# A DLRM tower on one core: gram batches spread between the one-hot picks, tables split early, and VectorE in a static order

## The edit

Four one-hot buffers instead of three; the ids lie in a ring of six turns instead of two whole chunks. The order of events changes: tables of turn u+1 are split among the picks of turn u; in even slots the gram batches are merged evenly with the picks, where they all came first; in odd slots the MLP's layers are placed around the picks. VectorE now walks the event list too, and builds the one-hot that is four picks ahead at each pick. In the sync engine's program the ids of a chunk's first two turns are loaded behind the bounce of the even slot, and those of the last two in the odd slot. The MLP pass of the last-but-one span moves behind the last gram, and the last scratch writes are shared with ScalarE's queue.

```diff
-RING = 3
+RING = 4
+ID_SLOTS = 6
 def filler(t):
     gram = [("gram", t - 1, b) for b in range(GRAM_BATCHES)]
...
-    c = t // 2
-    first = ODD_PICKS if t > 2 else SECOND_PICKS
-    return gram + [("pick", c, n) for n in range(first, PICKS)]
+    if t % 2 == 0:
+        first = ODD_PICKS if t > 2 else SECOND_PICKS
+        picks = [("pick", t // 2, n) for n in range(first, PICKS)]
+        return picks[:1] + merge(gram, picks[1:])
...
+    split = [("pairs", q, k) for k in range(PAIR_TILES)]
+    return picks[:1] + split + gram + one + picks[1:3] + two + picks[3:] + three
 def schedule():
...
+    out = [("table", n) for n in turn_tables(0)]
     for u in range(NU):
-        if u < NT:
-            out += [("table", n) for n in turn_tables(u)]
         out.append(("unit", 0, u))
         if u < NT:
-            out += [("pick", 0, n) for n in range(PICK_END[u - 1] if u else 0, PICK_END[u])]
+            picks = [("pick", 0, n) for n in range(PICK_END[u - 1] if u else 0, PICK_END[u])]
+            tables = [("table", n) for n in turn_tables(u + 1)] if u + 1 < NT else []
+            out += picks[:2] + tables + picks[2:]
+    out.append(("weights",))
...
-    out += [("gram", TILES - 1, b) for b in range(GRAM_BATCHES)]
-    out += [("mlp", LAST_Q + 1, m) for m in MLP_ITEMS]
+    out += [("gram", TILES - 1, b) for b in range(GRAM_BATCHES)] + [("write",)]
+    for q in range(LAST_Q, LAST_Q + 2):
+        out += [("pairs", q, k) for k in range(PAIR_TILES)] + sum(layers(q), [])
+def one_hots_at(event):
+    if event[0] != "pick":
+        return []
+    i = PICKS * event[1] + event[2] + RING
+    return [i] if i < PICKS * CHUNKS else []
         def _(sp):
             def load_ids(c, turn):
-                if c >= 2 and turn == 0:
-                    sp.wait_ge(one_hot_ready, PICKS * (c - 1))
+                n = NT * c + turn
+                if n >= ID_SLOTS:
+                    before, of = divmod(n - ID_SLOTS, NT)
+                    sp.wait_ge(one_hot_ready, PICKS * before + PICK_END[of])
...
-            for turn in range(NT):
-                load_ids(1, turn)
+            for n in range(NT, ID_SLOTS):
+                load_ids(*divmod(n, NT))
...
                 if t % 2:
-                    if (t + 3) // 2 < CHUNKS:
-                        for turn in range(NT):
-                            load_ids((t + 3) // 2, turn)
+                    if t < TILES - 1:
+                        load_ids((t + 1) // 2, NT - 2)
+                        load_ids((t + 1) // 2, NT - 1)
...
                 else:
                     bounce(t // 2 - 1)
                     if t >= 4:
                         store(t // 2 - 2)
+                    if t // 2 + 1 < CHUNKS:
+                        load_ids(t // 2 + 1, 0)
+                        load_ids(t // 2 + 1, 1)
+            bounce_tile(1)
             store(LAST_Q)
-            bounce_tile(1)
             store(LAST_Q + 1)
...
         def _(dve):
...
-            build_one_hots(1)
-            for c in range(2, CHUNKS):
-                split_pairs(c - 2)
-                build_one_hots(c)
-            for q in range(CHUNKS - 2, len(SPANS)):
-                split_pairs(q)
+            for i in range(RING):
+                build_one_hot(i)
+            for event in events:
+                for i in one_hots_at(event):
+                    build_one_hot(i)
+                if event[0] == "table":
+                    split_table(event[1])
+                elif event[0] == "weights":
+                    split_weights()
+                elif event[0] == "pairs":
+                    split_pairs(*event[1:])
```

More of the change, by code:

```diff
@@ L70 @@
 ODD_PICKS, SECOND_PICKS = 5, 20
+L1_ITEMS = [(acc, k) for acc, k in MLP_ITEMS if acc < H1_TILES]
+L2_ITEMS = [(acc, k) for acc, k in MLP_ITEMS if H1_TILES <= acc < ACCS - 1]
+L3_ITEMS = [(acc, k) for acc, k in MLP_ITEMS if acc == ACCS - 1]
 def merge(*lists):
@@ L86, in columns @@
     kind, which = event[0], event[1:]
+    if kind == "pairs":
+        return 0
     if kind == "gram":
@@ L92, in columns, with layers @@
     return (3 if acc < H1_TILES and k > 0 else 4) * SPANS[q][1]
+def layers(q):
+    return [[("mlp", q, m) for m in of_layer] for of_layer in (L1_ITEMS, L2_ITEMS, L3_ITEMS)]
 def filler(t):
     gram = [("gram", t - 1, b) for b in range(GRAM_BATCHES)]
[L98 to L105, removed]
-    c = t // 2
-    first = ODD_PICKS if t > 2 else SECOND_PICKS
-    return gram + [("pick", c, n) for n in range(first, PICKS)]
+    if t % 2 == 0:
+        first = ODD_PICKS if t > 2 else SECOND_PICKS
+        picks = [("pick", t // 2, n) for n in range(first, PICKS)]
+        return picks[:1] + merge(gram, picks[1:])
+    c = (t + 1) // 2
+    first = ODD_PICKS if t > 1 else SECOND_PICKS
+    picks = [("pick", c, n) for n in range(first)] if c < CHUNKS else []
+    if t == 1:
+        return picks[:2] + gram + picks[2:]
+    q = (t - 3) // 2
+    one, two, three = layers(q)
+    split = [("pairs", q, k) for k in range(PAIR_TILES)]
+    return picks[:1] + split + gram + one + picks[1:3] + two + picks[3:] + three
 def schedule():
-    out = []
+    out = [("table", n) for n in turn_tables(0)]
     for u in range(NU):
-        if u < NT:
-            out += [("table", n) for n in turn_tables(u)]
         out.append(("unit", 0, u))
         if u < NT:
-            out += [("pick", 0, n) for n in range(PICK_END[u - 1] if u else 0, PICK_END[u])]
+            picks = [("pick", 0, n) for n in range(PICK_END[u - 1] if u else 0, PICK_END[u])]
+            tables = [("table", n) for n in turn_tables(u + 1)] if u + 1 < NT else []
+            out += picks[:2] + tables + picks[2:]
+    out.append(("weights",))
     for t in range(1, TILES):
@@ L160, in build @@
         row_sb = sb("row_sb", [P, len(PART_KINDS), max(PART_KINDS)])
-        ids_sb = sb("ids_sb", [P, 2, len(PICKED), CHUNK], I32)
+        ids_sb = sb("ids_sb", [P, ID_SLOTS, 2 * CHUNK], I32)
         one_hot = sb("one_hot", [P, RING, 2 * CHUNK], F32R)
@@ L201, in build @@
         index_in = [sem(f"index_in{i}") for i in range(2)]
-        ids_in = [[sem(f"ids_in{i}_{k}") for k in range(NT)] for i in range(2)]
+        ids_in = [sem(f"ids_in{i}") for i in range(ID_SLOTS)]
         table_in = [sem(f"table_in{n}") for n in range(len(PICKED))]
@@ L210, in build @@
         one_hot_ready, one_hot_used, turn_taken = sem("one_hot_ready"), sem("one_hot_used"), sem("turn_taken")
-        gram_ready, gram_taken, scratch_out = sem("gram_ready"), sem("gram_taken"), sem("scratch_out")
+        gram_ready, gram_taken = sem("gram_ready"), sem("gram_taken")
+        scratch_out, last_out = sem("scratch_out"), sem("last_out")
         x_mlp_in, pairs_in = sem("x_mlp_in"), [sem(f"pairs_in{k}") for k in range(PAIR_TILES)]
@@ L227, in landed, with write_members @@
             return 16 * sum(UNIT_SIZES[m % NU] for m in range(n % ROW_SLOTS, n + 1, ROW_SLOTS))
+        def write_members(engine, own, to, members, written):
+            for s in members:
+                engine.dma_start(to[0:FEATURES, :, s], own[s:GROUP_COLS:MEMBERS, s]).then_inc(written, 16)
+                engine.dma_start(to[FEATURES:, WRAP_F:, s],
+                                 own[s:MEMBERS * SHIFTS:MEMBERS, s, WRAP_F:]).then_inc(written, 16)
         block = ctx.enter_context(nc.Block())
@@ L233, in load_ids @@
             def load_ids(c, turn):
-                if c >= 2 and turn == 0:
-                    sp.wait_ge(one_hot_ready, PICKS * (c - 1))
+                n = NT * c + turn
+                if n >= ID_SLOTS:
+                    before, of = divmod(n - ID_SLOTS, NT)
+                    sp.wait_ge(one_hot_ready, PICKS * before + PICK_END[of])
                 n0, n1 = turn_tables(turn)[0], turn_tables(turn)[-1] + 1
-                sp.dma_start(ids_sb[:, c % 2, n0:n1, :], picked_ids_c[c][n0:n1].unsqueeze(0).broadcast_to(
-                    [P, n1 - n0, CHUNK])).then_inc(ids_in[c % 2][turn], 16)
+                sp.dma_start(ids_sb[:, n % ID_SLOTS, :].rearrange("p (a m) -> p a m", m=CHUNK),
+                             picked_ids_c[c][n0:n1].unsqueeze(0).broadcast_to([P, n1 - n0, CHUNK])
+                             ).then_inc(ids_in[n % ID_SLOTS], 16)
             def load_table(n):
@@ L248, in load_x @@
                 sp.dma_start(x_tile[:, t % 2, :], x_t[:, t * TILE:(t + 1) * TILE]).then_inc(x_in[t % 2], 16)
[L250 to L254, removed]
             def read_pairs(of, groups, col):
@@ L267, in bounce @@
                 sp.wait_ge(gram_taken, GRAM_BATCHES * CHUNK_TILES * (c + 1))
-                write_gram(gram, scratch[c % 2])
+                write_members(sp, gram, scratch[c % 2], range(MEMBERS), scratch_out)
                 if c:
@@ L277, in bounce_tile @@
                 sp.wait_ge(gram_taken, GRAM_BATCHES * (TILES - 1 + j))
-                write_gram(last_gram[j], last_scratch[j])
+                write_members(sp, last_gram[j], last_scratch[j], range(2) if j else range(MEMBERS),
```

(55 more changed lines are left out.)

## The computation

```python
combined = concatenate([dense[:, None, :], e], axis=1)          # 2048 x 27 x 128
interactions = einsum('bfd,bgd->bfg', combined, combined)[:, iu0, iu1]   # 351 pairs
h = concatenate([dense, interactions, dense], axis=1)
h = maximum(h @ W_top1 + b_top1, 0)      # 512
h = maximum(h @ W_top2 + b_top2, 0)      # 256
y = h @ W_top3                           # 1
```

## The kernel as it stood

| what | value |
|---|---|
| profiled execution, time | 456.86 us |
| its span | 455.1 us |
| TensorE matmul busy (PE) | 380.2 us, 84% |
| VectorE / ScalarE / GpSimd busy | 161.1 / 168.9 / 288.0 us |
| PE idle before picks, waiting for one-hots | 31.4 us (15.6 us of it from 60 to 400 us) |
| PE idle before the MLP, waiting for split pairs | 11.3 us, once |
| granted TensorE clock, 90 to 115 us / 115 to 425 us / 440 to 456 us | 0.80 / 1.00 / 0.50 |
| MLP pass of 128 samples in slot 15, on PE | 408.35 to 418.32 us |
| last MLP pass of 128 samples, on PE | 437.76 to 453.25 us |

### Profiler output for the unedited kernel

One profiled execution on the slowest core, in us unless ns is written; L12 is line 12 of the kernel. 1 busy time (PEld: TensorE's weight loads), 2 busy tenths in 40 slices (PEclk: granted clock), 3 DMA queues, 4 the chain that ended last, 5 costly groups with the idle time before them and its releaser, 6 DMA issues.

```text
span 455.1 us, 7373 instructions
## 1 busy us (share of the span) xinstructions
PE 380.2 (84%) x2976; PEld 358.3 (79%) x2976; DVE 161.1 (35%) x337; ACT 168.9 (37%) x360; POOL 288.0 (63%) x292
## 2 busy tenths in 40 slices
PE   0665599929999898989898989898999999998457
PEld 0565599929799887989798969896999789877446
DVE  2565626430029300850067005900392118210010
ACT  2322143415352535244443534253525352533301
POOL 5777437777777776777777777777777767500000
PEclk9988889968999999999999999999999999999855
DMA  7799382469226452669255334544352126130110
GB/s 212 269 252 155 105 92 63 105 142 105 76 73 150 83 128 54 145 93 111 84 129 107 87 112 102 123 82 115 82 143 61 52 61 164 48 68 2 27 29 1
DMA packets 62571, 46.55 MB, mean 102 GB/s; under 512 B 41845, under 2 KB 56405, under 8 KB 62538
## 3 DMA queue, kind: packets, MB, share of 16 engines
q1 hardware_dynamic: 53034, 27.11, 30.6%
q0 software_dynamic: 9216, 18.89, 15.8%
q10 hardware_dynamic: 288, 0.08, 0.1%
HBM read 38.69 MB, written 7.36 MB: 101 GB/s over the span
## 4 chain that ended last, share of the span: by engine, by line
PE 69%; SPq 12%; DMA 7%; DVE 5%; ACT 3%; issue 3%; DVEq 0%
PE gram_ps L365 23%; PE mlp_ps L421 22%; PE turn_ps L381 18%; PE unit_ps L350 6%; DMA b_sb<-b 3%; DVE one_hot L532 3%; SPq L237 3%; SPq L307 2%; SPq L242 2%; SPq L252 2%; SPq L253 2%; DMA gram_scratch<-gram 2%; DMA raw_pairs<-gram_scratch 1%; ACT emb L447 1%; DVE pairs L551 1%
## 5 line engine op out<-in xcount | busy, mean ns | idle before, releaser
L337 POOL DMA_INDIRECT rows<-tbl,index x288 | 287.8, 999 | 106.9 <-issue 83.8
L532 DVE TENSOR_SCALAR one_hot<-ids_sb,row_sb 128x512 fp32r<-128x512 int32 x272 | 131.7, 511 | 213.4 <-PE turn_ps L381 201.7
L381 PE MATMUL turn_ps<-one_hot,halves 128*128 128x256 f32 x1088 | 155.6, 299 | 31.4 <-DVE one_hot L532 31.4
L381 PEld LDWEIGHTS turn_ps<-one_hot,halves 128*128 128x128 f32 x1088 | 143.7, 200 | 35.1 <-issue 15.6
L365 PE MATMUL gram_ps<-emb 128*108 128x108 f32 x1024 | 109.7, 266 | 7.5 <-ACT emb L447 6.5
L365 PEld LDWEIGHTS gram_ps<-emb 128*108 128x108 f32 x1024 | 106.3, 179 | 10.3 <-ACT emb L447 9.4
L466 ACT COPY gram<-gram_ps 108x432 f32<-108x432 f32 x128 | 66.5, 519 | 71.4 <-PE gram_ps L365 69.8
L421 PE MATMUL mlp_ps<-pairs,wp 117*128 117x256 f32 (+1 forms) x324 | 53.5, 312 | 11.4 <-DVE pairs L551 11.3
L447 ACT COPY emb<-unit_ps 128x512 f32<-128x512 f32 (+1 forms) x80 | 43.7, 546 | 46.9 <-PE unit_ps L350 46.2
L421 PEld LDWEIGHTS mlp_ps<-pairs,wp 117*128 117x128 f32 x324 | 46.3, 206 | 13.1 <-DVE pairs L551 11.9
L350 PE MATMUL unit_ps<-eye_sb,rows 128*128 128x128 f32 x288 | 45.4, 276 | 13.1 <-DMA rows<-tbl,index 13.1
(11 more groups left out here) (13 smaller groups left out, 24.6 us busy)
## 6 DMA issues: line engine op xcount, KB each, us to landing
ids_sb<-picked_ids SPq DMA_DIRECT2D x32, 256.0 KB, 11.3
gram_scratch<-gram SPq DMA_DIRECT2D x28, 182.2 KB
rows<-tbl,index POOLq DMA_INDIRECT x288
gram<-tbl SPq DMA_DIRECT2D x6, 512.0 KB, 7.3
raw_pairs<-gram_scratch SPq DMA_DIRECT2D x21, 117.0 KB
emb<-tbl SPq DMA_DIRECT2D x2, 640.0 KB, 14.3
gram_scratch<-gram SPq DMA_DIRECT2D x28, 42.2 KB
x_tile<-x_t SPq DMA_DIRECT2D x16, 64.0 KB, 2.1
```

Source lines behind the costliest of these rows:

```text
L337: nc.gpsimd.indirect_dma_start(out=rows[:, n % ROW_SLOTS, a, :], out_offset=None, in_=tables[f], in_offset=bass.IndirectOffsetOnAxis(ap=in ...
L381: last = nc.tensor.matmul(turn_ps[(NT * c + turn) % 2][:, a * CHUNK:(a + 1) * CHUNK], halves[:, half, at:at + DIM], one_hot[:, (PICKS * c ...
L532: nc.vector.tensor_scalar(one_hot[:, i % RING, 0:(n1 - n0) * CHUNK], ids_sb[:, c % 2, n0:n1, :].rearrange("p a m -> p (a m)"), row_sb[:, k ...
```

## A guess before measuring

TensorE, busy 84%, bounds the kernel; 456 + 108 (six ids waits) + 14 (clock) + 3 (slot 15) - 11 (old wait) - 8 (start) - 7 (one-hots) - 15 (end) = 540 us, range 512 to 562 us.

## Timing with the edit

Run time went up by 17.1%.

The changed kernel takes 532.9 us, the median of 4 runs (531.16 to 534.76), against 455.84 us before (4 runs); the ratio is 1.171, 95% interval 1.166 to 1.176. The profiled execution's span grew from 455.1 to 532.9 us, by 77.8 us.

What follows compares the result with a forecast made beforehand.

Steps and rivals of the forecast that it cites:

- The wait's length: Even slots t = 2 to 12, TensorE idle for the next chunk's first one-hot: 18 us in six slots, 108 us.
- The lower clock behind each wait: Pick matmuls and the gram behind each of six stalls run at a lower granted clock: 14 us.
- Slot 15: In slot 15 the kernel now waits some 3 us for its pairs.
- The gains: Given back: 11 us old wait near 100 us, 8 us start, 7 us smaller one-hot waits, 15 us end.
- 108 + 14 + 3 - 11 - 7: Six ids waits, lower clock, slot 15's pairs, less the old wait near 100 us and smaller one-hot waits.
- The way to the other side: If ids landed with little of the bounce ahead, each stall near 2 us: about 435 us; faster by over 0.3% 0.04.

## Looking back

### Why the prediction was right, and where its terms were off

**The main cause.** In even slots the change lets the gram batches of a chunk end at the end of the slot and queues the next chunk's first ids loads behind the write and read-back of that gram. VectorE, which now works off one static list, waits for those ids, and TensorE for VectorE's one-hot: six waits of 17.9 to 19.5 us, 112.2 us in all. With the ids loads alone put ahead of the write and read-back, the time fell from 532.9 to 466.3 us and the waits for one-hots from 116.9 to 3.6 us; with the gram alone put first in the slot again, it fell to 449.1 us; with both, to 420.0 us.

**The wait's length: right.** The prediction worked it out as 12.9 us in the queue, 5.7 us for the load, 0.6 us for the one-hot, less 1.3 us of work that was left: 18 us, six times, 108 us. Measured were 112.2 us. In the period from 144 to 164 us the same sum is 12.9 + 6.5 + 0.6 - 1.3 = 18.7 us, the wait that the trace shows there. For the load the prediction took the least of its times before (5.7 us, with a median of 11.3) and gave no reason. The six loads that mattered took 5.67 to 6.66 us; with the median the forecast would have been some 34 us higher and outside its range. That this choice came out was luck. Put ahead of the wait for the scratch writes and of the reads, the loads shortened one wait from 18.7 to 14.2 us, and the kernel by 32.7 us.

**The lower clock behind each wait: about right.** 14 us were forecast; with the gram first and the ids loads ahead, and so without the waits, TensorE is busy 11.0 us less (370.5 against 381.5 us).

**Slot 15: the wait was there, but its releaser was another and its size too small.** The prediction had some 3 us for split pairs. TensorE waited 1.0 us for a copy into `emb` and then 6.3 us for ScalarE's gram copy, which waited until the scratch writes had landed, so that it could overwrite the buffer. The prediction overlooked this dependence. It decided nothing here, since the ids wait hides it in the other slots, but with the ids moved ahead it comes to light in seven slots with 47.0 us.

**The gains: right in kind, too small at the start, a little too large at the end.** 8 us were forecast for the earlier splits and the fewer loads ahead of the weights, without a sum behind them. The first gram matmuls, before and after, start 15.1 us apart:

```profile
57.23 4.94 PE L365 MATMUL gram_ps<-emb 128*108 128x108 f32 x32
...
42.13 3.36 PE L400 MATMUL gram_ps<-emb 128*108 128x108 f32 x32
```

Up to there TensorE waits 4.7 us for one-hots in place of 15.8, and is busy 24.0 us in place of 28.4 with the same matmuls, at a granted clock of 0.96 in place of 0.88. The end was forecast at 15 us, with 10 us for the MLP pass of 128 samples that was moved behind the last gram; that pass took 9.0 us before (409.30 to 418.33 us: what starts at 408.35 us is the last layer of the pass ahead of it). The end gave 12.1 us: from the start of the last gram to the end it was 35.5 us before, plus these 9.0 us, against 32.4 us after. ScalarE issues four scratch writes there (4.6 us without a copy), TensorE waits 3.15 us for it, and the moved pass runs partly at lower clock (granted 0.50 from 512 to 520 us). From the first gram to the last, less the moved pass, the forecast was 107 us more than before (108 + 14 + 3 - 11 - 7), and 105.0 us were measured. So the kernel was 7 us faster than forecast at the start and 2 us in the middle, and 3 us slower at the end: the start makes most of the difference between 540 us forecast and 532.9 us measured.

**The way to the other side** was that the ids might land with little of the bounce ahead of them, at about 435 us. With the ids loads put ahead of the bounce the kernel took 466.3 us, beside 453.7 us for the kernel before: the gain would still have been missed, because of ScalarE's wait for the scratch writes.

**What the spread alone does.** In the kernel before, with only the gram spread, the time rose from 452.7 to 532.1 us. So the ids are one of three things that hang on the bounce: with them out of the way it is ScalarE's overwrite of `gram`, and in the old order of VectorE it is the split of the pairs. The late end of the gram is the common root; the ids loads behind the bounce are what ends last in this change.

### What to carry to other kernels

Before work is spread evenly over a slot, ask who waits for its end: a batch that feeds a long round trip belongs at the head of the slot, so that the rest of the slot covers the 20 us, however evenly TensorE would look otherwise. A load that depends on nothing goes out ahead of a queue's waits, never behind them: here that was worth 67 us of 532.9. In this kernel the load's place in the queue decided how early it could be issued: 12.3 us after the last gram copy had ended in the changed kernel, 7.7 us after it from the middle of the bounce, and 20 us before it from ahead of the bounce (one period of each, near 140 us). And when one wait is taken away, look for the next reader of the same round trip before the gain is booked: with the ids loads put ahead, 113 us of waits for one-hots went (116.9 to 3.6), and 41 us of others came in their place (waits for gram copies, 6.3 to 47.0).

### What the runs showed of the hardware

A wait of 6.8 us can cost as much low clock as one of 18.7 us, but the price does not follow the wait's length alone. Windows of the changed kernel with the ids loads put ahead of the bounce (stretch, its length, busy time of PE, PEld, DVE, ACT and POOL, granted clock, DMA share, GB/s): full clock with TensorE busy, then its wait, then the work behind it.

```profile
132.00:140.00 8.00, 7.44 (x68) 7.26 (x67) 5.02 (x10) 2.90 (x8) 5.94 (x7) 1.00 0.25 61
...
144.00:147.80 3.80, 0.00 (x0) 0.00 (x0) 0.00 (x0) 0.54 (x2) 2.88 (x4) 0.50 0.67 161
147.80:150.00 2.20, 2.17 (x12) 2.17 (x13) 0.00 (x0) 0.76 (x2) 1.50 (x2) 0.50 0.45 129
150.00:153.00 3.00, 3.00 (x18) 3.00 (x18) 2.16 (x6) 1.16 (x3) 0.00 (x0) 0.50 0.53 152
153.00:157.00 4.00, 4.00 (x36) 3.93 (x35) 0.00 (x0) 2.18 (x5) 2.79 (x3) 0.94 0.44 77
```

And the changed kernel, behind its wait of 18.7 us:

```profile
155.00:164.00 9.00, 0.00 (x0) 0.00 (x0) 0.60 (x2) 0.00 (x0) 0.00 (x0) 0.50 0.68 87
164.00:167.00 3.00, 2.97 (x16) 3.00 (x16) 2.74 (x9) 0.30 (x1) 0.00 (x0) 0.50 1.09 103
167.00:171.00 4.00, 4.00 (x32) 3.98 (x31) 0.70 (x3) 1.78 (x4) 0.00 (x0) 0.71 0.97 78
171.00:175.00 4.00, 4.00 (x39) 3.93 (x38) 0.00 (x0) 2.64 (x5) 2.56 (x3) 1.00 0.24 53
```

In both, the granted clock is 0.50 late in the wait and still when the work resumes: from 147.8 to 153 us in the first and from 164 to 167 us in the second. It is 0.94 and 1.00 in the last rows.

The whole price is seen in TensorE's busy time, which grows when the same matmuls run at the lower clock: in the changed kernel four pick matmuls took 1.19 us at 164.03 us, at a granted clock of 0.50, and eight took 1.20 us at 143.81 us, at 1.00. The changed kernel has 381.5 us. These are lines of the pages of four variants of it, in this order: the ids loads ahead of the bounce; the ids loads between the scratch writes and the wait for them; the gram first in even slots; the gram first and the ids loads ahead.

```profile
PE 380.5 (82%) x2976; PEld 363.6 (78%) x2976; DVE 164.2 (35%) x337; ACT 166.9 (36%) x360; POOL 290.4 (62%) x292
...
PE 375.9 (75%) x2976; PEld 358.2 (72%) x2976; DVE 161.3 (32%) x337; ACT 167.9 (34%) x360; POOL 287.1 (58%) x292
...
PE 376.9 (85%) x2976; PEld 357.6 (80%) x2976; DVE 160.1 (36%) x337; ACT 169.4 (38%) x360; POOL 291.2 (65%) x292
...
PE 370.5 (88%) x2976; PEld 349.8 (84%) x2976; DVE 162.0 (39%) x337; ACT 169.2 (40%) x360; POOL 290.0 (69%) x292
```

The last of them has no such waits. Against it, the changed kernel, with six waits of 17.9 to 19.5 us and one of 6.3 us, is busy 11.0 us longer; seven of 6.3 to 7.4 us go with 10.0 us. But six of 12.7 to 15.3 us and one of 7.3 us go with 5.4 us, and six of 4.8 to 8.0 us with 6.4. Each figure is of one execution and holds its start and end too; what decides the price within these bounds, the runs do not show.
